# Value projection in six chunks of 512 columns, paired tail copies and squares on ScalarE in a fused attention and expert kernel

**Trace summary.** One profiled execution on the slowest core, in us unless ns is written; L12 is line 12 of the kernel. 1 busy time (PEld: TensorE's weight loads), 2 busy tenths in 40 slices (PEclk: granted clock), 3 DMA queues, 4 the chain that ended last, 5 costly groups with the idle time before them and its releaser, 6 DMA issues.

```text
span 2187.7 us, 59387 instructions
## 1 busy us (share of the span) xinstructions
PE 1977.0 (90%) x17550; PEld 1877.8 (86%) x17550; DVE 1606.8 (73%) x5773; ACT 1188.7 (54%) x3994; POOL 1222.8 (56%) x2823
## 2 busy tenths in 40 slices
PE   3378999999999999999999999999997599999997
PEld 3367898999989899998989999899996499999997
DVE  3444888888888888888888888888876477777774
ACT  2343666566566656656665665666564255555553
POOL 0221666666666666666666666666656245555444
PEclk9686999999999999999999999999999699999999
DMA  9467444544454454444445544544453244444432
GB/s 201 85 193 202 127 124 118 135 123 114 116 135 117 118 136 125 114 115 132 121 118 132 130 112 115 132 122 118 128 132 83 57 76 75 74 74 74 74 48 25
DMA packets 306911, 248.89 MB, mean 114 GB/s; under 512 B 87010, under 2 KB 299585, under 8 KB 306801
## 3 DMA queue, kind: packets, MB, share of 16 engines
q1 hardware_dynamic: 249788, 217.03, 38.6%
q0 software_dynamic: 41984, 19.26, 6.7%
q10 hardware_dynamic: 15093, 12.03, 2.0%
HBM read 121.13 MB, written 108.18 MB: 105 GB/s over the span
## 4 chain that ended last, share of the span: by engine, by line
PE 33%; POOL 30%; issue 23%; DVE 5%; ACT 3%; DMA 3%; POOLq 2%; SPq 0%; ACTq 0%; DVEq 0%
PE bank L1609 29%; POOL slot_rows L783 8%; POOL probs_n L807 4%; POOL probs_n L806 3%; POOL tick L685 2%; PE bank L1774 2%; POOL rs L727 2%; ACT probs L994 2%; DMA bias_raw<-in_L_attn_b_qkv 1%; POOL x_norm L745 1%; PE bank L1907 1%; POOL x_norm L746 1%; POOL rms L753 1%; POOLq L479 1%; POOL out_rows L888 1%
## 5 line engine op out<-in xcount | busy, mean ns | idle before, releaser
L806 POOL TENSOR_TENSOR probs_n<-probs,row_inv 83x128 f32<-83x128 f32 x512 | 207.8, 406 | 245.3 <-DVE row_inv L1336 244.2
L994 ACT ACTIVATE probs<-bank,neg_max 83x165 f32<-83x165 f32 x512 | 197.9, 391 | 192.2 <-DVE neg_max L1331 189.5
L888 POOL DMA_INDIRECT out_rows<-y_out,token_i x128 | 205.6, 1607 | 86.6 <-issue 74.9
L783 POOL DMA_INDIRECT slot_rows<-z_row,slot_i x128 | 220.6, 1724 | 40.3 <-issue 37.3
L1609 PE MATMUL bank<-xt_h,wq_h 128*128 128x166 f32 x768 | 213.3, 278 | 2.0 <-DVE o_l L1352 2.0
L1609 PE MATMUL bank<-xt_l,wq_hb 128*128 128x166 f32 x768 | 213.4, 278 | 0.0
L1609 PE MATMUL bank<-xt_h,wq_l 128*128 128x166 f32 x768 | 213.2, 278 | 0.0
L1609 PE MATMUL bank<-xt_h,wq_hl 128*128 128x166 f32 x768 | 213.1, 278 | 0.0
L1774 PE MATMUL bank<-ident,probs_n 83*128 83x83 f32 x1024 | 142.5, 249 | 77.0 <-DVE pt_h L1343 54.3
L1609 PE MATMUL bank<-xt_l,wq_h 128*128 128x166 f32 x768 | 212.0, 276 | 0.0
L807 POOL TENSOR_TENSOR probs_n<-probs,row_inv 83x126 f32<-83x126 f32 x512 | 211.2, 413 | 0.0
(11 more groups left out here) (257 smaller groups left out, 8140.8 us busy)
## 6 DMA issues: line engine op xcount, KB each, us to landing
v_rows<-v_out SPq DMA_DIRECT2D x128, 288.0 KB, 2.6
v_rows<-v_out SPq DMA_DIRECT2D x128, 240.0 KB, 3.5
v_h<-v_rows SPq DMA_DIRECT2D x64, 384.0 KB
v_l<-v_rows SPq DMA_DIRECT2D x64, 384.0 KB
v_rest<-v_rows SPq DMA_DIRECT2D x192, 126.0 KB
q_h<-q_h SPq DMA_DIRECT2D x32, 330.0 KB, 3.5
slot_rows<-empty_row ACTq DMA_DIRECT2D x8, 1313.0 KB
zs_in<-slot_rows SPq DMA_DIRECT2D x32, 328.2 KB
```

What stands on the lines that cost most here:

```text
L783: pool.indirect_dma_start(out=slot_rows, out_offset=bass.IndirectOffsetOnAxis(ap=slot_i[0:m, t, k:k + 1], axis=0), in_=z_row[0:m, t, :], i ...
L806: nc.gpsimd.tensor_tensor(probs_n[:, g % 2, t, 0:KEYS], main, inv.to_broadcast([T0, KEYS]), ALU.mult)
L888: pool.indirect_dma_start(out=out, out_offset=bass.IndirectOffsetOnAxis(ap=token_i[:, c, t:t + 1], axis=0), in_=y_out[:, c % 2, t, :], in_ ...
L994: nc.scalar.activation(probs[:, g % 3, t, 0:S], src[:, t, 0:S], ACT.Exp, bias=neg_max[:, g, t:t + 1], accum_out=row_sum[:, g, t:t + 1]).th ...
```

**Timings so far.**

- time, median of 3: 2191.11 us (2191.01 to 2192.65)
- profiled execution, its own time: 2189.47 us
- its span: 2187.7 us, mean granted TensorE clock 0.968
- busy: TensorE, VectorE, ScalarE, GpSimd: 90%, 73%, 54%, 56% of the span
- window 600 to 900 us (stage 2), TensorE busy: 287.75 of 300 us, clock 1.00
- same window, VectorE, ScalarE, GpSimd busy: 245.96, 181.70, 197.93 us

**Computes.**

```python
h = concat([tok(x), txt], axis=1)                     # 32 x 165 x 192
qkv = layernorm(h) @ W_qkv + b_qkv                    # 192 x 4608
attn = softmax(einsum('bhqd,bhkd->bhqk', q, k)) / sqrt(192)
h = h + einsum('bhal,bhlv->bhav', attn, v).reshape(b, n, 1536) @ W_proj + b_proj
z = 2 * buf;  z = z * rsqrt(mean(z * z) + 1e-6) * norm_w     # buf: layernorm(h) routed to 8 x 1650 slots
y = buf + einsum('ech,edh->ecd', silu(g) * u, w2)            # g, u = split(z @ w13.T)
h = h + weighted sum of each token's two y
```

**Patch.** The values are made in 2 x 3 chunks of 512 columns; five stand in steps 4 to 8, the sixth after the keys. `v_out` has two slots. The 64-row tails of a query or key chunk pair are laid out so that one copy takes two heads from two neighbouring banks; each copies and subtracts 64 x 330 elements, and the bank of the even chunk is let go with that of the odd. ScalarE's tail copies wait for VectorE's main part (`main_low`). The squares of the RMS norm go to ScalarE in step 5. The transposes `xt` and `zt` use two banks each. Some small VectorE and GpSimd work changes its place.

```diff
-V_SLOTS = 3
+V_SLOTS = 2
+V_COLS = 512
+V_PARTS = 3
...
-                uses += [v[s - 4]] if s >= 4 and leads else []
...
+                uses += [v[s - 4]] if 4 <= s < 9 and leads else []
...
+        def tail_banks(part, kind, n):
+
+
+            begin = {"before": 0, "first": uses.size("before")}.get(part, uses.size("before") + uses.size("first"))
+            first = (begin + uses.lists[part].index((kind, n - 1))) % GB
+            assert first + 1 < GB
+            return ring_banks[:, first:first + 2, 2 * SP:2 * SP + S].rearrange("p k s -> p s k")
...
             def qk_high(i, part, kind, n):
                 src = use(part, i, (kind, n))
...
-                nc.scalar.copy(pairs[:, :, 2 * n:2 * n + 2], src[:, 0:2, 0:S].rearrange("p k s -> p s k"))
-                nc.scalar.copy(r[0:64, 2 * n, :], src[0:64, 2, 0:S])
-                nc.scalar.copy(r[0:64, 2 * n + 1, :], src[64:128, 2, 0:S]).then_inc(ring_act, 1)
+                by_token = lambda t: t[:, 0:ROWS].rearrange("p (s j) -> p s j", j=HEADS)
+                last = nc.scalar.copy(by_token(main)[:, :, 2 * n:2 * n + 2], src[:, 0:S, :])
+                if n % 2:
+                    a.wait_ge(main_low, (0 if part == "before" else i * 4 + 4) + 2 * (kind == "k") + n // 2 + 1)
+                    ends = tail_banks(part, kind, n)
+                    for half in range(2):
+                        js = slice(2 * (n - 1) + 2 * half, 2 * (n - 1) + 2 * half + 2)
+                        last = nc.scalar.copy(by_token(pair)[0:64, :, js], ends[64 * half:64 * half + 64])
+                last.then_inc(ring_act, 1)
...
+            def squares(b):
+                a.wait_ge(z_ready, b + 1)
+                for t in range(2):
+                    nc.scalar.activation(square[:, t, :], z_row[:, t, 0:D], ACT.Square,
+                                         accum_out=rms[:, 0, t:t + 1]).then_inc(z_squares, 1)
...
             def qk_low(i, part, kind, n):
...
+                last = nc.vector.tensor_tensor(by_token(lm)[:, :, js], src[:, 0:S, :], by_token(hm)[:, :, js].bitcast(F32), ALU.subtract)
+                if n % 2 == 0:
+                    last.then_inc(main_low, 1)
+                else:
+                    ends = tail_banks(part, kind, n)
+                    for half in range(2):
+                        js = slice(2 * (n - 1) + 2 * half, 2 * (n - 1) + 2 * half + 2)
+                        dst = by_token(q_l1)[0:64, :, js] if kind == "q" else by_token(pair)[64:128, :, js]
+                        last = nc.vector.tensor_tensor(dst, ends[64 * half:64 * half + 64], by_token(pair)[0:64, :, js].bitcast(F32), ALU.subtract)
+                    last.then_inc(ring_dve, 2)
...
-                nc.vector.scalar_tensor_tensor(low, src[0:m, 0:2 * D], float(D) ** -0.5, high.bitcast(F32),
+                nc.vector.scalar_tensor_tensor(low, src[0:m, 0:V_COLS], float(D) ** -0.5, high.bitcast(F32),
...
-            def ln2_squares(i):
...
                         if s == 7:
                             choose_likelihood(i - 1)
+                            choose_most(0)
                         if s == 8:
-                            choose_most(0)
                             choose_first(0)
+                            choose_most(1)
                         if s == 9:
-                            choose_most(1)
-                        if s == 10:
                             choose_first(1)
                             choose_weights()
...
-                    if s == 8 and two_follow:
-                        ln1_stat(i + 2)
-                    if s == 4 and follows:
-                        ln2_squares(i - 1)
...
+                if two_follow:
+                    ln1_stat(i + 2)
...
-                cols = slice(2 * W + c * 2 * D, 2 * W + (c + 1) * 2 * D)
-                passes(dst[0:m, 0:2 * D], products(x_side(first, m), w_side(cols))).then_inc(ring_full, 1)
+                cols = slice(2 * W + c * V_COLS, 2 * W + (c + 1) * V_COLS)
+                passes(dst[0:m, 0:V_COLS], products(x_side(first, m), w_side(cols))).then_inc(ring_full, 1)
...
-                    if s >= 4 and leads:
+                    if 4 <= s < 9 and leads:
                         v_product(i, part, s - 4)
```

More of the change, by code:

```diff
@@ L68, in __init__ @@
         k = [("k", n) for n in range(4)]
-        v = [("v", n) for n in range(8)]
-        xt, y, routing = [("xt", 0)], [("y", 0), ("y", 1)], [("zt", 0), ("log", 0), ("cnt", 0)]
+        v = [("v", n) for n in range(2 * V_PARTS)]
+        xt, y, routing = [("xt", 0), ("xt", 1)], [("y", 0), ("y", 1)], [("zt", 0), ("zt", 1), ("log", 0), ("cnt", 0)]
         def turn(follows, leads):
@@ L76, in turn @@
                 uses += [("pv", s - 3)] if s >= 3 else []
-                uses += routing[0:1] if s == 5 and follows else []
-                uses += routing[1:2] if s == 6 and follows else []
+                uses += routing[0:2] if s == 5 and follows else []
+                uses += routing[2:3] if s == 6 and follows else []
                 uses += y[0:1] if s == 9 else []
-                uses += [v[s - 4]] if s >= 4 and leads else []
[L81 to L84, removed]
+                uses += [v[s - 4]] if 4 <= s < 9 and leads else []
+            if not leads:
+                return uses + routing[3:] + y[1:]
+            return uses + (routing[3:] if follows else []) + q + k + v[5:] + y[1:]
         self.lists = {
-            "before": xt + v[:4] + q + k + v[4:],
+            "before": xt[:1] + v[:4] + q + v[4:5] + k + v[5:],
             "first": turn(False, True),
@@ L159, in sem @@
             return persistent.enter_context(nc.semaphore(name))
-        bank = [persistent.enter_context(nc.psum_tensor(f"bank{n}", [128, 512], F32)) for n in range(8)]
-        ring = bank[:GB]
+        ring_banks = persistent.enter_context(nc.psum_tensor("ring_banks", [128, GB, 512], F32))
+        ring = [ring_banks[:, n, :] for n in range(GB)]
+        bank = ring + [persistent.enter_context(nc.psum_tensor(f"bank{n}", [128, 512], F32)) for n in range(GB, 8)]
         score_bank = bank[5:7]
@@ L336, in build @@
         q_doubled = sem("q_doubled")
+        main_low = sem("main_low")
         o_doubled = [sem(f"o_doubled{t}") for t in range(2)]
-        v_stored = [sem(f"v_stored{n}") for n in range(8)]
+        v_stored = [sem(f"v_stored{n}") for n in range(2 * V_PARTS)]
         v_loaded = [sem(f"v_loaded{n}") for n in range(2)]
@@ L415, in pieces @@
             both = lambda t: t.rearrange("p n (k d) -> p n k d", k=2)
-            return [(both(dst[:, :, 0:256]), src[:, :, :, 0:128]), (both(dst[:, :, 256:]), src[:, :, :, 128:D])]
+            four = lambda t: t.rearrange("p (g b) c -> p g b c", b=2)
+            tails_ = src.rearrange("p n k d -> p (n k) d").rearrange("p (g h b) d -> p g h b d", h=2, b=2)
+            return [(both(dst[:, :, 0:256]), src[:, :, :, 0:128])] + [
+                (four(dst)[:, :, b, 256:].rearrange("p g (h d) -> p g h d", h=2), tails_[:, :, :, b, 128:D]) for b in range(2)]
         def runs_of(g):
@@ L525, in _ @@
             sp.dma_start(bias_raw[0:paired, 0:256].rearrange("n (k d) -> n k d", k=2), pairs[:, :, 0:128]).then_inc(bias_loaded, 16)
-            sp.dma_start(bias_raw[0:paired, 256:].rearrange("n (k d) -> n k d", k=2), pairs[:, :, 128:D]).then_inc(bias_loaded, 16)
+            for b in range(2):
+                ends = b_qkv[0:2 * W].rearrange("(g h b d) -> g h b d", h=2, b=2, d=D)[:, :, b, 128:D]
+                sp.dma_start(bias_raw[b:paired:2, 256:].rearrange("n (h d) -> n h d", h=2), ends).then_inc(bias_loaded, 16)
             sp.dma_start(bias_raw[paired:, :], b_qkv[2 * W:3 * W].rearrange("(n c) -> n c", c=2 * D)).then_inc(bias_loaded, 16)
@@ L561, in v_chunk @@
             def v_chunk(n):
-                (first, m), c = V_TOKENS[n // 4], n % 4
+                (first, m), c = V_TOKENS[n // V_PARTS], n % V_PARTS
                 rows = v_rows.rearrange("a (s h) d -> s a (h d)", h=HEADS)
-                return rows[first:first + m, :, c * 2 * D:(c + 1) * 2 * D]
+                return rows[first:first + m, :, c * V_COLS:(c + 1) * V_COLS]
             def head_rows(a, g, first, n):
@@ L574, in store_v @@
                     sp.wait_ge(ring_dve, position(part, turn, ("v", n), "d"))
-                    sp.dma_start(v_chunk(n), v_out[0:V_TOKENS[n // 4][1], n % V_SLOTS].bitcast(F32)).then_inc(v_stored[n], 16)
+                    sp.dma_start(v_chunk(n), v_out[0:V_TOKENS[n // V_PARTS][1], n % V_SLOTS].bitcast(F32)).then_inc(v_stored[n], 16)
             def load_v(b, t):
-                for stored in v_stored[4 * t:4 * t + 4]:
+                for stored in v_stored[V_PARTS * t:V_PARTS * (t + 1)]:
                     sp.wait_ge(stored, b * 16 + 16)
@@ L748, in rms_scale @@
             def rms_scale(b):
-                wait(z_squares, b + 1)
+                wait(z_squares, b * 2 + 2)
                 ss, v, y, t, u = (rms[:, k, :] for k in range(5))
@@ L825, in turn @@
                     rms_scale(i - 1)
```

(128 more changed lines are left out.)

37 lines of the change are left out of this document (16 added, 21 removed).

**Predicted.** TensorE was taken as nearly always busy in stage 2, with waits inside the head steps. Waits shortened by 0.6 us and 0.2 us of work removed gave 0.8 us a turn, over 31 turns 25 us: 2165 us, between 2140 and 2195.

**Effect.** Slower: a run takes 1.6% more time than it did.

| | before | changed |
|---|---|---|
| time, median | 2191.06 us (2190.99 to 2192.65, 4 runs) | 2225.66 us (2221.76 to 2229.25, 4 runs) |
| profiled execution, its span | 2187.7 us | 2226.8 us |

The ratio is 1.0156 (95% interval 1.0133 to 1.0178): 34.6 us slower, where about 25 us faster had been forecast. That lies outside the forecast range of 2140 to 2195 us.

What follows compares the result with a forecast made beforehand.

Steps and rivals of the forecast that it cites:

- What the paired tails save in the query and key products is mostly slack: Query and key products: TensorE runs without waits, so VectorE's 3.7 us less work in paired tails is off the path.
- The wait before the transposes of step 9 would shrink, and 0.6 us of a turn's waits would go: Head steps: TensorE's waits for VectorE or GpSimd, estimated 2.5 us a turn, would lose 0.6 us net.
- 30 value matmuls of 0.225 us instead of 40 of 0.17, 0.2 us saved: TensorE's value chunks: fewer, longer matmuls and two opening gaps of 0.07 us gone save 0.2 us a turn.
- Squares on ScalarE and two slots might delay ScalarE: Step 5: squares of some 0.8 us delay the probability copy; with two slots a value copy may wait for a store.
- The rival in which ScalarE holds back exponentials: Six steps: ScalarE delays exponentials and probability copies over 0.3 us each, kernel about 2215 us; chance of slower 0.14.
- The gain of a turn was taken 31 times: Stage 2: 0.8 us saved a turn, counted over 31 turns, makes 25 us less.

**Why the prediction was wrong.**

The forecast was 2165 us, 25 us faster; measured were 2225.66 us against 2191.06, 34.6 us slower. The main cause is two waits of TensorE for VectorE in every steady turn, one new (0.67 us, ahead of the next sequence's scores) and one grown (from 0.78 to 1.30 us, ahead of the transposes of step 9), each made by a rearrangement that the forecast had called harmless or had not weighed. With both rearrangements undone (tails copied chunk by chunk, first expert choice back in step 8) the kernel took 2189.59 us, ratio to before 0.9998 (0.9972 to 1.0025), and its steady turns were 32.4 us shorter in total than the changed kernel's. Between the two profiled kernels a steady turn grew from 47.95 to 48.70 us, 21.9 us over 29 turns, and the first turn, a second and smaller loss, by 12.5 us. So the two waits cost more than the steady turns lost; what else the change does gave part of it back there, and the first turn took it away.

- **What the paired tails save in the query and key products is mostly slack, as TensorE runs there without waits: the step that failed.** It put the cost of the pairing at nothing, without a reason. No run contradicts that the work saved brings nothing there. But a tail copy now reads two banks, and in this program it runs only while VectorE reads neither. So ScalarE waits for VectorE's main part of the even chunk, and VectorE waits for ScalarE's tails: about 1 us of standing on each side for a pair, and a pair takes about 3.1 us. In the turn that was read the last key tails land at 960.45 us, and TensorE, which could have started the next scores at 959.89, 0.09 us after its last matmul's start, starts them at 960.58: 0.69 us late. The time of the last result counts here, not the busy time, which fell by 4.3 us a turn on VectorE. With the tails alone copied chunk by chunk again the kernel took 2212.7 us, 13 us less, and that wait was gone.
- **The wait before the transposes of step 9 would shrink, and 0.6 us of a turn's waits would go: the second step that failed.** The forecast saw the wait of 0.78 us, counted longer value chunks in front of it and less work on VectorE, and expected a gain. The wait grew to 1.32 us. The diff also moved three small operations of the expert choice (0.6 us) from step 8 to step 7, straight ahead of the low parts of the probabilities for which TensorE waits. They stood in the diff and were left out of the sum. With the first choice alone back in step 8 the wait fell to 0.60 us and the kernel took 2207.7 us, 18 us less. That 0.60 is less than 0.78 fits the idea that longer value chunks fill the wait, but VectorE also had less other work, and no run separates the two.
- **30 value matmuls of 0.225 us instead of 40 of 0.17, 0.2 us saved: mis-sized.** A matmul of 512 columns measured 0.23 us; five with their opening take some 1.16 us, and six chunks 7.0 us, the same as eight of 0.87.
- **Squares on ScalarE and two slots might delay ScalarE: not seen in steady turns.** In the profile nothing waits for the squares, and where ScalarE stood ahead of a value copy it was for TensorE's products alone. The rival in which ScalarE holds back exponentials named 2215 us and the right side, for a reason that did not occur.
- **The gain of a turn was taken 31 times: the first turn is not like the others.** In it ScalarE stands in the issues of nine clearing transfers (the last seven take 50.0 us before and 58.9 us in the changed kernel) while values are stored, and TensorE's granted clock over the turn is 0.65 instead of 0.73. With the clearing issued ahead of the turn in both kernels the first turns took 45.09 and 45.34 us, and the kernels were 27.7 us apart instead of 34.6. Why the issues take longer in the changed kernel stays open. No wait for a store is seen in the first turn. Three slots were not measured, as they no longer fit into SBUF.

With both rearrangements undone, what is left of the change makes a steady turn 0.58 us shorter by the median and 0.36 us by the mean (four long turns, told below, make the difference), short of the 0.8 us forecast.

**What to carry to other kernels.**

Merging copies saves busy time and can cost latency: ask when the last result lands and what stands ready to cover it, above all where two engines drain the same PSUM bank and are made to take turns. When small operations change their step, find the producer behind them for which the bounding engine already waits; 0.6 us ahead of it was worth 18 us in 2200. Cut both traces at an event that comes once in each turn: that splits a loss into first turn, steady turns and tail in one look.

**What the runs showed of the hardware.**

- The clock can fall inside a stage that looks steady. With the tails copied chunk by chunk and the first choice back in step 8 a turn took 47.35 us by the median, but four of the 29, every fourth turn from the middle of the stage on, took 49.07 us or more. These are stretches of that kernel: the start of a normal turn, then a long turn up to, in and after the dip. The columns are the length, busy us (and instructions) of TensorE, its weight loads, VectorE, ScalarE and GpSimd, then the granted clock, the DMA share and GB/s:

```profile
934.99:937.96 2.97, 2.02 (x21) 1.54 (x19) 2.34 (x14) 2.31 (x11) 2.70 (x8) 1.00 0.23 54
982.33:985.30 2.97, 2.01 (x21) 1.53 (x19) 2.33 (x14) 2.30 (x11) 2.71 (x8) 1.00 0.19 34
985.30:988.60 3.30, 3.30 (x22) 3.23 (x23) 2.01 (x8) 1.69 (x7) 2.92 (x9) 0.56 1.07 304
988.60:1031.40 42.80, 41.95 (x389) 38.68 (x387) 33.85 (x127) 25.80 (x94) 25.12 (x66) 0.99 0.44 113
```

  For 3.3 us the clock is 0.56, nearly all of it at the lower level of 1.2 GHz, after 2.97 us in which TensorE was busy for 2.01 us; then it is 2.4 GHz again. In that dip the scores' matmuls start 0.14 us apart instead of 0.08, and the turn is 1.7 us longer. The Trainium skill's "TensorE: Matmul & The Clock Gate", section "What's actually happening", tells of a gate that follows how busy TensorE has been; the trace agrees as far as the clock fell right after a stretch in which TensorE stood for a third of the time. But the normal turn started with the same 2.02 us of work in 2.97 us and kept its clock, so these rows do not tell which turn is hit, and that stays open. Turns over 49 us were none of 29 before, one in the changed kernel, five with only the tails put back and three with only the choice put back.
- One VectorE pass over 64x330 elements took 0.50 us on the keys where two over 64x165 had taken 0.48 us each: twice the elements for nearly the same time, with PSUM as the source. The same shape on the queries took 0.61 us by the mean.
- Issuing a transfer of 1.2 to 1.3 MB held ScalarE for 6 to 11 us, in each of the last seven of the nine clearing transfers of the first turn. How long varies with what runs beside it: nine issues one behind the other took 49.3 us in the kernel before and 49.8 us in the changed one, spread over the steps of the first turn 52.1 and 61.8 us.
